# High and low halves of gathered rows summed into the same 256 columns

**Profiler page.** One profiled execution on the slowest core, in us unless ns is written; L12 is line 12 of the kernel. 1 busy time (PEld: TensorE's weight loads), 2 busy tenths in 40 slices (PEclk: granted clock), 3 DMA queues, 4 the chain that ended last, 5 costly groups with the idle time before them and its releaser, 6 DMA issues.

```text
span 2123.1 us, 30415 instructions
## 1 busy us (share of the span) xinstructions
PE 1254.5 (59%) x6583; PEld 934.0 (44%) x6584; DVE 1022.3 (48%) x3654; ACT 370.2 (17%) x1168; POOL 798.1 (38%) x851
## 2 busy tenths in 40 slices
PE   2679899455746465456545646545564565455663
PEld 2578787332534343335333424433443343333443
DVE  8988999124533333334334333433433343334347
ACT  7426565110100000001000100000100000001010
POOL 0000142534444443533535444353453453534410
PEclk9779999766878687777778877777787787877786
DMA  7002033322222222222222222221222222222213
GB/s 171 2 2 79 25 99 89 92 75 65 78 73 62 74 71 61 79 64 67 73 66 72 67 74 64 64 82 57 74 73 66 69 80 63 78 63 74 65 32 121
DMA packets 88000, 148.71 MB, mean 70 GB/s; under 512 B 31017, under 2 KB 60041, under 8 KB 87327
## 3 DMA queue, kind: packets, MB, share of 16 engines
q0 software_dynamic: 37536, 102.55, 16.7%
q1 hardware_dynamic: 28810, 24.55, 4.3%
q10 hardware_dynamic: 21606, 21.05, 3.4%
HBM read 132.83 MB, written 12.80 MB: 69 GB/s over the span
## 4 chain that ended last, share of the span: by engine, by line
another core or an unknown queue 32%; issue 23%; PE 17%; DVE 16%; SPq 5%; ACT 4%; ACTq 1%; DMA 1%; DVEq 0%; POOL 0%; POOLq 0%
PE bank L859 8%; PE bank L804 4%; SPq L354 3%; DVE keyA L1013 2%; DVE keyB L1013 2%; DVE big_t L968 2%; DVE keyA L1012 2%; DVE keyB L1012 2%; ACT keyB L591 1%; PE bank L827 1%; PE bank L849 1%; DVE big_g L1410 1%; ACT xn L455 1%; ACT h_s L461 1%
## 5 line engine op out<-in xcount | busy, mean ns | idle before, releaser
L421 POOL DMA_INDIRECT gath<-table,idx_stage x782 | 745.6, 953 | 935.9 <-SPq L356 645.6
L1216 DVE TENSOR_SCALAR onehot<-iota_b,row_of,minus_row 128x128 bf16 x978 | 270.3, 315 | 571.7 <-issue 387.9
L859 PE MATMUL bank<-w_sb,keyB 128*125 128x256 f32 x800 | 279.0, 524 | 381.3 <-ACT keyB L591 374.9
L859 PEld LDWEIGHTS bank<-w_sb,keyB 128*125 128x125 f32 x800 | 212.3, 273 | 468.5 <-ACT keyB L591 415.2
L804 PE MATMUL bank<-gath,onehot 128*128 x978 | 293.4, 408 | 197.3 <-SPq L353 88.0
L849 PE MATMUL bank<-vv,w_sb 128*128 128x125 f32 x1600 | 220.8, 291 | 127.3 <-issue 126.2
L804 PEld LDWEIGHTS bank<-gath,onehot 128*128 x978 | 94.9, 97 | 384.6 <-issue 280.3
L849 PEld LDWEIGHTS bank<-vv,w_sb 128*128 128x128 f32 x1600 | 207.1, 208 | 105.3 <-issue 103.4
L591 ACT ACTIVATE keyB<-bank,b_sb 128x125 f32<-128x125 f32 x400 | 108.5, 378 | 701.8 <-remote 659.4
L1246 DVE SCALAR_TENSOR_TENSOR WT<-bank,norm,WT 125x256 f32<-125x256 f32 x50 | 24.2, 483 | 345.5 <-issue 149.6
L599 ACT ACTIVATE WT<-bank,norm 125x256 f32<-125x256 f32 x50 | 23.7, 473 | 784.8 <-PE bank L811 437.7
(11 more groups left out here) (281 smaller groups left out, 1563.2 us busy)
## 6 DMA issues: line engine op xcount, KB each, us to landing
gath<-table,idx_stage POOLq DMA_INDIRECT x782
onehot<-in_x ACTq DMA_DIRECT2D x50, 125.0 KB
parts<-table ACTq DMA_DIRECT2D x50, 125.0 KB
h_s<-in_x ACTq DMA_DIRECT2D x50, 125.0 KB
big_g<-in_x SPq DMA_DIRECT2D x5, 1120.0 KB
table<-parts SPq DMA_DIRECT2D x50, 112.0 KB
out<-big_g SPq DMA_DIRECT2D x8, 560.0 KB
w_sb<-in_L_ffn_w SPq DMA_DIRECT2D x2, 1024.0 KB
```

What stands on the lines that cost most here:

```text
L421: g.indirect_dma_start(out=gath[:, j, :], out_offset=None, in_=table[:, :], in_offset=bass.IndirectOffsetOnAxis(ap=idx_stage[:, j:j + 1], ...
L859: last = t.matmul(bank[7][0:P, 0:C], hid[:, k, :], w2_sb[:, k, :], start=k == 0, stop=k == HC - 1)
L1216: last = nc.vector.tensor_scalar(onehot_g[:, slots, u * 128:(u + 1) * 128].rearrange("p a r -> p (a r)"), iota_b[:, :], row_of[:, bass.ds( ...
```

**Starting point.**

| what | value |
|---|---|
| median of 3 runs | 2126.64 us (2115.68 to 2128.21) |
| profiled execution, its own time | 2125.14 us |
| its span | 2123.1 us |
| mean granted TensorE clock | 0.783 |
| PE busy | 1254.5 us (59%) |
| VectorE busy | 1022.3 us (48%) |
| GpSimd busy | 798.1 us (38%) |
| ScalarE busy | 370.2 us (17%) |
| L421 gathers | x782, 953 ns each, 745.6 us busy |
| L804 sum products | x978, 408 ns each, 293.4 us |
| L599 low-sum activation on ScalarE | x50, 473 ns each |
| L1246 high + low on VectorE | x50, 483 ns each |

**Computes.**

```python
xn = layernorm(x)
h = norm * (xn @ W.T + bias)                  # norm = rsqrt(1 + degree)
agg = segment_sum(h[cols], rows)              # 100,000 gathered rows
gnn = norm * (agg + h)
x = x + gnn + mix(xn)                         # mix: linear attention, gated, projected
z = layernorm(x)
x = x + z + selected(z * ...)                 # top-k rows get an FFN 256 -> 1024 -> 256
```

**Change tried.** The products into 512 columns become two products into the same 256 columns, one with the high half and one with the low half of the rows, both with the same weights (identity or one-hot). The bank then holds the sum of both halves. ScalarE's activation of the low sum is gone with its waits, and VectorE takes norm and the unscale row in one instruction instead of two.

```diff
             def window(w, j, first=False, last=False):
                 if not last:
                     loads(w + 1, 1 - j)
-                a.wait_ge(s["sum"], w + 1)
-                a.wait_ge(s["x1"], w + 1)
-                a.activation(low[:, :], bank[0][0:P, C:2 * C], ACT.Identity, scale=norm[:, bass.ds(w, 1)]).then_inc(s["low"], 1)
                 if not first:
                     hidden(w - 1)
...
-                t.matmul(bank[0][:, 0:PART], ident_b[0:P, :], hself[:, j, :],
-                         start=True, stop=False, skip_group_check=True).then_inc(s["selfused"], 1)
+                for half in range(2):
+                    last = t.matmul(bank[0][:, 0:C], ident_b[0:P, :], hself[:, j, half * C:(half + 1) * C],
+                                    start=half == 0, stop=False, skip_group_check=True)
+                last.then_inc(s["selfused"], 1)
...
-                    for u in range(GROUP):
-                        last = t.matmul(bank[0][:, 0:PART],
-                                        onehot_g[:, hot_slots, u * 128:(u + 1) * 128].rearrange("p a r -> p (a r)"),
-                                        gath_g[:, slots, u * PART:(u + 1) * PART].rearrange("p a c -> p (a c)"),
+                    for u in range(2 * GROUP):
+                        last = t.matmul(bank[0][:, 0:C],
+                                        onehot_g[:, hot_slots, u // 2 * 128:(u // 2 + 1) * 128].rearrange("p a r -> p (a r)"),
+                                        gath_g[:, slots, u * C:(u + 1) * C].rearrange("p a c -> p (a c)"),
                                         start=False, stop=False, skip_group_check=True)
...
                 v.wait_ge(s["sum"], w + 1)
-                v.wait_ge(s["low"], w + 1)
-                nc.vector.scalar_tensor_tensor(agg[:, :], bank[0][0:P, 0:C], norm[:, wi], low[:, :],
-                                               ALU.mult, ALU.add).then_inc(s["xh"], 1)
-                v.wait_ge(s["xh"], w * 2 + 1)
-                v.sem_inc(s["issued"], 1)
-                nc.vector.tensor_tensor(agg[:, :], agg[:, :], unscale[:, :], ALU.mult).then_inc(s["xh"], 1)
-                v.wait_ge(s["xh"], w * 2 + 2)
+                nc.vector.scalar_tensor_tensor(agg[:, :], bank[0][0:P, 0:C], norm[:, wi], unscale[:, :],
+                                               ALU.mult, ALU.mult).then_inc(s["xh"], 1)
+                v.wait_ge(s["xh"], w + 1)
                 v.sem_inc(s["issued"], 1)
```

**Forecast.** The prediction took GpSimd's run of gathers to set the 33 us window, times 50; minus 2 us of epilogue and plus 5 to 10 us of visits summed to plus 3 to 8 us: 2131 us, range 2095 to 2165.

**After the run.** Run time went up by 2.0%.

The changed kernel takes 2168.31 us (median of 10 runs, 2163.86 to 2178.82) against 2127.42 us of the kernel before beside it (10 runs). The ratio is 1.0205, 95% interval 1.0184 to 1.0227: slower by about 41 us. The forecast was no change, 2131 us. The profiled execution took 2176.55 us with a span of 2174.7 us at a mean granted clock of 0.775 (before 0.783).

What follows compares the result with a forecast made beforehand.

Steps and rivals of the forecast that it cites:

- What bounds the loop: Window loop: about 3.5 us to the first freed slot, 16 gathers at 1.25 us, 3 us, then 7 us: 33 us.
- The epilogue lies in the shadow: After the sum: removed ScalarE activation (473 ns) and VectorE pass (426 ns) are covered by gathers; minus 2 us in all.
- A visit's growth: Sum visits: two more products each, 0.1 to 0.2 us longer with the sequencer's work; weight loads mostly overlap.
- the first freed slot: Window start, about 3.5 us in: only visits before it cost path time, 0.1 to 0.2 us per window, plus 5 to 10 us.
- the Gelus' wait: ScalarE before its first Gelu: 15.0 us per window, tied to gathers; if tied to ScalarE's or VectorE's stream instead, 2077 us.

**Why the prediction was wrong.**

**What bounds the loop: right.** The prediction said that a window lasts as long as its run of about 16 gathers plus what must follow it. With half of the gathers left out the kernel before took 1621 us instead of 2123 us, 10.5 us less per window for 8 gathers at 1.25 us.

**The epilogue lies in the shadow: right in direction, undersized.** The prediction gave the missing ScalarE activation and VectorE pass minus 2 us, in the last window or two. With that part of the change alone the ratio was 0.9964 (0.9943 to 0.9985), 8 us faster.

**A visit's growth: undersized, but not what cost the time.** The prediction put 0.1 to 0.2 us on a visit; steady visits went from 0.86 to about 1.14 us. In the 16 windows where TensorE's signals came on time, the window grew by 0.4 us.

**The step that failed: that the added products cost only their own time, and only up to the first freed slot.** They lie inside the run of gathers, and there the price of a TensorE instruction is not its duration. The main cause of the 41 us is that the split holds back TensorE's signals in the sum stage: the signals of the closing product and of the turn of z were on time in all 47 windows before; after, the turn's comes late in 31 of 47 (the closing product's by over 3 us in 26 of them), with 11.1 us on average from the closing product to ScalarE's copy. The up product then cannot start inside the run and ends behind it (34 windows against 4). The down product starts 2.0 us later behind the last gather (5.4 us instead of 3.4), and 1.0 us of that comes back, as from the down product to the projection takes 4.5 us instead of 5.5. That leaves 1.0 us of the 1.1 us by which a window grew; this is 51 us in the profiled pair and 41 us in the timed runs.

The part that comes back goes with TensorE's clock. Before, in 37 of 47 windows, the mean granted clock under the down product was below 0.7: its products first came every 0.43 us (the 1.2 GHz level) and only then every 0.22 us (2.4 GHz), and it took 5.9 us to the projection. In the window shown below TensorE had been busy for 1.3 us of the 14.6 us ahead of it. After, it mostly followed right behind the up product: in 26 of 47 windows the clock was above 0.95, and it took 3.6 us. Its Gelus were no readier than before (the last ended 1.3 us after its start, before 1.1 us). The same clock made the late up product dearer: behind the hold its 32 pieces took 5.33 us at a mean granted clock of 0.72 in one window, against 3.7 us at 1.00 where nothing held them. One window's down product before, then one after:

```profile
1238.65 5.95 PE L859 MATMUL bank<-w_sb,keyB 128*125 128x256 f32 x16 [5.95 <-ACT keyB L591]
...
1215.09 3.72 PE L858 MATMUL bank<-w_sb,keyB 128*125 128x256 f32 x16 [0.54 <-ACT keyB L591]
```

The granted clock was 0.61 from 1238.6 to 1244.5 us before, and 1.00 from 1215.0 to 1218.6 us after.

That it is the split: with only the products split, and the old columns and epilogue kept, the ratio was 1.0216 (1.0178 to 1.0253), the whole loss. That it is the number of TensorE instructions, not their columns, the visits' length or the signals: 20 products of 8 columns per window behind the last visit, which take 0.72 us in the records and signal nothing, gave a ratio of 1.039 and late signals in 43 of the 46 windows with gathers; one more signal on each visit without an instruction gave 1.0015 and no late window. All windows show the order: with at most 16 sum products between the last pause of the gathers and the closing product its signal came at once (46 windows before, 15 after), and with 17 to 32 it came 1.3 to 15.5 us after the record (31 windows after). That the gathers take part: of the 46 windows of the kernel with the tiny products, the only three that were not late are those whose last gather had ended 1.3 to 2.7 us before the closing product.

**How it could have been read before.** The kernel before had the same hold, one step later. In its timeline of the window that begins at 1208 us, whose run of gathers goes from 1211.77 to 1233.07 us, the up product has 28 of its 32 pieces in 3.3 us, and then one every 2.8 us (start us, us, engine, line, work [idle before <-releaser]):

```profile
1219.76 3.29 PE L849 MATMUL bank<-vv,w_sb 128*128 128x125 f32 x28
...
1223.94 0.27 PE L849 MATMUL bank<-vv,w_sb 128*128 128x125 f32 x1 [0.90 <-issue]
...
1226.75 0.37 PE L849 MATMUL bank<-vv,w_sb 128*128 128x125 f32 x1 [2.54 <-issue]
...
1229.54 0.37 PE L849 MATMUL bank<-vv,w_sb 128*128 128x125 f32 x1 [2.42 <-issue]
...
1232.34 0.37 PE L849 MATMUL bank<-vv,w_sb 128*128 128x125 f32 x1 [2.43 <-issue]
```

And the Gelus waited for a held signal: the piece that ends the first half of the up product has its record from 1221.43 to 1221.71, the trace has its signal at 1237.45, and the first Gelu starts at 1237.47. TensorE had 28 of its 32 pieces done when the hold began to bite, so instructions added ahead of them push the up product over the edge. I saw the Gelus' wait and tied it to the gathers, but did not ask which signal it waited for.

The Trainium skill, "Perfetto Trace Analysis", section "Tensor Engine Instruction (MATMUL, LD_WEIGHTS)", says that a TensorE record's end is computed, not observed, and that the signal goes out only after PSUM has acknowledged the writes. The trace agrees that record and signal can part: in one window after the change, ScalarE and VectorE started 11.7 us after the record of the turn they both waited for. The Trainium skill, "TensorE: Matmul & The Clock Gate", section "The cost: per-tile semaphore tail", adds 26.3 ns for each signal to the tail behind a group of tiled products; an estimate from that figure is 489 visits x 26.3 ns = 13 us if all of it were on the path. The run with one more signal per visit measured 3 us (ratio 1.0015, 1.0 to 1.003), so most of it is not.

**What stays open.** The runs show that gathers in flight, and the count of TensorE instructions, decide when its signals arrive. They do not show which part of the chip holds them, nor whether the signal is late or the product itself ends later than its record says; the up product's last pieces, one every 2.8 us, show that TensorE too goes slowly there. Weight loads and products were not told apart (each product brings a weight load), nor the issue of gathers from their transfers. With half of the gathers left out in both kernels, the changed one was 3.8% slower (62 us), more than the 41 us with all gathers. In the profiled pair, 87 us apart, 67 us lie in the 19 windows with late signals and 20 us in the 27 others; how late signals and longer visits mix there was not tested further.

**What to carry to other kernels.**

Where one engine's long run (here GpSimd's gathers) covers the others, look at the order in which signals come out of that cover, and at how much slack the last one has: a short product can be dear if it comes ahead of a signal that others wait for. Compare the record of a signalling instruction with the start of the engine it releases; a gap of microseconds that two waiters share, or a releaser that the profile cannot name, points to a held signal. Saving about 1 us of covered epilogue per window by doubling the number of TensorE instructions in the sum was the wrong trade; the same epilogue saving without the split was worth 8 us, in a kernel that leaves the low halves out of its result.

**What the runs showed of the hardware.**

- While GpSimd issued indirect gathers back to back (one per 1.25 us), the signal of the product that closes the sum came 1.3 to 15.5 us after its record when 17 to 32 sum products had gone since the gathers' last pause (31 windows of the changed kernel), and within 0.5 us with at most 16 (61 windows of both kernels). Held signals of the turn came at the latest 4.3 us after the issue of the last gather.
- Twenty products of 8 columns, 0.72 us of records, cost 84 us over 50 windows (ratio 1.039), 1.7 us per window.
- Splitting a product of 512 columns in two of 256 with the same weights cost little time in the array (0.60 to 0.71 us per visit), but 0.28 us per visit in all (0.86 to 1.14 us).
- The same 16 products took 5.95 us at a mean granted clock of 0.61, after a stretch almost without products, and 3.72 us at 1.00, right behind other products.
